# Bidirectional Mamba layer on 8 cores: light tiles convolved from the banks of sums, the gate read from PSUM, decayed matrices as moving operand in column halves

## The chip, the cores and the metric

One Trainium2 chip, all 8 of its cores. Four cores share one sequence of 2048 tokens; the batch has two sequences. Each core writes the output of its own quarter (512 tokens) and takes no data from another core. The metric is the device time of the slowest core, in microseconds (us). Engines: PE (matrix), PEld (its weight loads), DVE (vector), ACT (scalar), POOL (gpsimd), SP (DMA queue).

## The reference, cut to what matters

Everything is fp32. `HD` 64, 8 heads, state 128, chunks of 128 tokens, `d_inner` 512, `d_model` 256.

```python
def mamba2(x, ...):                         # once forward, once on the reversed sequence
    z, xBC, dt = split(x @ W_in.T)
    xBC = silu(depthwise_causal_conv(xBC, conv_w, conv_b))     # 4 taps
    xs, B, C = split(xBC)
    dt = softplus(dt + dt_bias); A = -exp(A_log)
    y = ssd(xs * dt, dt * A, B, C)          # chunked state-space scan
    y = y + D * xs
    y = y * silu(z)
    y = y * rsqrt(mean(y * y) + EPS) * norm_w
    return y @ W_out.T
# ssd, per chunk: Yd = (C B^T * L) Xd   with L = exp(segsum(A)), lower triangular
#                 state = decay * state + B^T (decay_states * Xd)
#                 Yo = exp(Acum) * (C state);   result Yd + Yo
x = x + mamba2(layernorm(x)) + reverse(mamba2(reverse(layernorm(x))))
x = x + ffn(layernorm(x))                   # activations and weights rounded to an fp6 grid, blocks of 32
```

## The kernel before

The program of every engine is written out by hand: a table `ORDER` gives, for each engine, the sequence of steps (functions) it runs, and the n-th mention of a name is call n. Engines wait on each other through semaphores; each runs its list strictly in that order.

**Light segments.** A core needs the scan state at both borders of its own segment, so it also projects the three other segments of its sequence ("light" ones, `LIGHT` = 3, 5 tiles of 128 channels each, tiles k = 0 to 14), convolves them and reduces them to states. Its own segment has 6 tiles, convolved twice, once per direction (k = 15 to 20 and 21 to 26). A projection (`project_x`, L630) makes 128 channels x 512 tokens in one of four rotating PSUM banks. For a light tile ACT then copies the raw values to SBUF (`take_x` into `rawl`, L1325), and multiplies tap 3 and adds the bias in the bank itself (`center`, L1355). DVE adds taps 1 and 2 (`tap1`, `tap2`, L1072), reading the raw copy; the last one moves the sum from the bank to SBUF. Tap 0 is a DVE op (`tap0`) on some tiles. On the others ("pooled", 12 light and 7 own) ACT multiplies it into a buffer (`tap0_mul`, L1369) and POOL adds it (`tap0_add`, L1541). `statistics`, `group_shift` and `take_lo` belong to the layernorm and the transposed input ahead of the projections.

**Light states.** `turn_lx` (transposes), `weigh` (DVE, L1101), `light_state` (PE, L768), 12 times each.

**Own chunks.** Eight steps n (4 chunks forward, then 4 backward). `front_x` transposes xs, `xs_dt` (DVE) scales it into `xd`. `front_e` builds exponents in banks 2 and 3, `decays` (ACT) takes the exp into `ee` (128 x 1024), `make_m` (DVE, L1126) multiplies in C B^T. For y: `skip` (ACT, L1401) wrote D * xs into `dx` once per direction; `diag_t` (PE, L832) transposes it into bank 6, and `diag_m` (PE, L840) adds 8 products, one per head, with the 128x128 matrix in `ee` as the stationary operand and 64 columns of `xd` moving. `from_state` (PE) puts C * state in bank 4, `decayed_yo` (DVE, L1140) scales it to SBUF, `make_y` (DVE, L1145) adds bank 6. `gate` (POOL, L1561) multiplies by silu(z), `square`, `rms_mean`, `rms_pow` find the norm, `scale_u` and `norm_u` (forward) or `make_u` (backward) apply it. `to_state` and `new_state` carry the state on. The second direction's convolutions use the space of the last light segment (`room_for`), so they start after the last `turn_lx`, and `silu_own` 1 has to follow them before steps 4 to 7 can start.

**Tail.** For each chunk `turn_u`, `out_proj` (PE), then on DVE the layernorm and the rounding (`x2_stats`, `round_...`), `turn_qd`, `ffn`, `tail_out`.

One fp32 matmul instruction stands as two MATMUL records in the profile.

Of the kernel before, what the change touches and what calls it, by code (L numbers as in the profile page):

```python
# [6 lines left out]
ALU = mybir.AluOpType  # L7
# [8 lines left out]
P = 128  # L16
BATCH = 2
SEQ = 2048
DM = 256
# [82 lines left out]
def convs_through(s):  # L102
# [9 lines left out]
        keep_warm keep_warm keep_warm keep_warm turn_xn keep_warm keep_warm turn_xn keep_warm keep_warm  # L112
        keep_warm project_half project_half project_x keep_warm project_x project_half project_half keep_warm
        keep_warm project_x turn_xn project_x keep_warm turn_xn project_x keep_warm project_x project_dt
        project_x keep_warm keep_warm keep_warm turn_xn turn_xn project_x project_x project_x project_dt
        turn_xn turn_lb turn_xn project_x project_dt turn_xn project_dt project_x turn_dt project_halo
        project_x turn_weights project_x project_x turn_lx keep_warm turn_lx project_x project_x project_x
        project_x turn_lb project_x cumulate project_x project_z project_z project_z turn_lx turn_lx
        light_state light_state light_state light_state turn_lx turn_lx turn_lb turn_parts turn_lx light_state
        turn_lx light_state turn_lx light_state light_state turn_lx turn_lx project_z turn_lx light_state  # L120
        turn_ob light_state front_x light_state light_state front_e make_g front_x front_x from_state front_x
        front_e diag_t to_state diag_m from_state to_state diag_t diag_m front_e from_state front_e diag_t
        diag_m front_e front_e diag_t to_state diag_m from_state front_x make_g turn_ob front_x from_state
        front_x diag_t to_state diag_m front_e to_state front_x diag_t from_state diag_m front_e from_state
        diag_t to_state diag_m turn_u own_rows from_state out_proj diag_t diag_m turn_u turn_u own_rows
        out_proj own_rows out_proj turn_u own_rows out_proj turn_qd keep_warm ffn keep_warm keep_warm
# [71 lines left out]
def bimamba_fp6_kernel(nc, x_light, x_halo, x_own, w_in_t, w_out_t, w_ffn, cblock, out):  # L198
# [5 lines left out]
    with ctx:  # L204
# [45 lines left out]

        space_a = sb("space_a", [P, LIGHT * JL * (PAD + SEG)])
        space_b = sb("space_b", [P, 2 * JL * SEG])
        space_o = sb("space_o", [P, 2 * JX * SEG])

# [1447 lines left out]
```

## Time and profile before

| | us |
|---|---|
| median of 3 runs (lowest, highest) | 158.58 (158.54, 159.11) |
| the profiled execution | 159.47 |
| its span on the slowest core (core 7; all: 153.9 to 157.7) | 157.7 |
| PE, DVE, ACT, POOL busy | 142.3, 129.6, 106.1, 97.3 |

The span runs from the first to the last instruction of the core; 1.8 us of the profiled execution lie outside it. Busy shares are averages over the whole program; the stretches that matter are read one by one in the rows below.

### The profile page before, as it was taken

How to read it: one execution, taken by the hardware profiler on the slowest of the kernel's cores; microseconds unless marked ns; L12 is line 12 of the kernel's file. 1: busy time of each engine (PE TensorE's matmuls, PEld its weight loads, DVE VectorE, ACT ScalarE, POOL GpSimd, SP SyncE). 2: the span in 40 equal slices, each digit the busy share in tenths (PEclk: the TensorE clock that was granted, in tenths of full speed). 3: DMA queues.
4: the chain of work that ended last, by engine and by line, in shares of the span. 5: the costliest groups of instructions: out<-in, count | busy, mean ns of one | idle time of the engine just before them, and what ended most of it. 6: DMA issues, size and time to landing. Idle time of an engine off the chain costs nothing. (4 is left out here: it accounts for less than half of the span.)

```text
span 157.7 us, 2654 instructions; the slowest of 8 cores (153.9 to 157.7 us)
## 1 busy us (share of the span) xinstructions
PE 142.3 (90%) x754; PEld 101.6 (64%) x754; DVE 129.6 (82%) x278; ACT 106.1 (67%) x171; POOL 97.3 (62%) x120
## 2 busy tenths in 40 slices
PE   7999399779998598999999998998999999998673
PEld 2459287458785387774576656773877677986441
DVE  0673799999999998965965999998479798999972
ACT  3075579998999999999887970388996523231130
POOL 5113689888955012539836664969999996736432
PEclk9999959999999999999999999999999999999999
DMA  5799940000000000000000000000000000000011
GB/s 121 173 286 338 315 164 2 4 0 2 0 0 2 4 2 0 0 0 0 5 6 5 1 0 0 6 0 2 0 4 0 0 0 4 0 0 2 2 67 67
DMA packets 2894, 6.25 MB, mean 40 GB/s; under 512 B 576, under 2 KB 1344, under 8 KB 2880
## 3 DMA queue, kind: packets, MB, share of 16 engines
q1 hardware_dynamic: 2880, 6.08, 13.0%
q8 instruction: 6, 0.10, 0.3%
q14 instruction: 8, 0.07, 0.1%
HBM read 5.51 MB, written 0.52 MB: 38 GB/s over the span
## 5 line engine op out<-in xcount | busy, mean ns | idle before, releaser
L1541 POOL TENSOR_TENSOR space_o<-space_o,tap 128x512 f32<-128x512 f32 x11 | 14.8, 1354 | 15.2 <-ACT tap L1369 12.3
L630 PE MATMUL bank<-xnh,wih 128*128 128x512 f32 (+1 forms) x50 | 20.1, 401 | 3.8 <-DVE space_o L1072 2.9
L630 PE MATMUL bank<-xnh,wil 128*128 128x512 f32 (+1 forms) x50 | 18.4, 367 | 0.0
L630 PE MATMUL bank<-xnl,wih 128*128 128x512 f32 (+1 forms) x50 | 18.3, 366 | 0.0
L840 PEld LDWEIGHTS bank<-space_x,space_a 128*128 128x128 f32 x128 | 15.3, 192 | 2.7 <-issue 2.6
L1355 ACT ACTIVATE bank<-bank,cb 128x512 f32<-128x512 f32 x21 | 15.6, 755 | 0.2
L840 PE MATMUL bank<-space_x,space_a 128*128 128x64 f32 x128 | 15.3, 273 | 0.0
L630 PEld LDWEIGHTS bank<-xnh,wih 128*128 128x128 f32 x50 | 9.8, 197 | 7.5 <-issue 6.2
L1101 DVE TENSOR_TENSOR space_x<-bank,wl 128x512 f32<-128x512 f32 x12 | 8.0, 688 | 6.3 <-PE bank L768 5.2
L1072 DVE SCALAR_TENSOR_TENSOR bank<-space_a,cb,bank 128x512 f32<-128x512 f32 x18 | 13.1, 747 | 0.1
L768 PE MATMUL bank<-space_x,btl 128*128 128x512 f32 x24 | 11.8, 599 | 0.1
L1541 POOL TENSOR_TENSOR space_b<-space_b,tap 128x512 f32<-128x512 f32 x8 | 10.2, 1291 | 2.6 <-ACT tap L1369 1.9
L1410 ACT ACTIVATE space_a<-bank 128x512 f32<-128x512 f32 x16 | 8.7, 595 | 4.6 <-PE bank L806 4.5
L1416 ACT ACTIVATE space_n<-space_a 128x512 f32<-128x512 f32 x8 | 5.0, 627 | 9.2 <-POOL space_a L1561 9.2
L1561 POOL TENSOR_TENSOR space_a<-space_a,sz 128x512 f32<-128x512 f32 x8 | 11.1, 1385 | 0.1
L630 PEld LDWEIGHTS bank<-xnl,wih 128*128 128x128 f32 x50 | 9.7, 195 | 1.6
L1072 DVE SCALAR_TENSOR_TENSOR space_o<-rawo,cb,space_o 128x512 f32<-128x512 f32 x15 | 10.6, 743 | 0.0
L1493 POOL TENSOR_TENSOR rstd<-vs,mhalf 128x2 f32<-128x2 f32 (+2 forms) x5 | 4.7, 950 | 9.2 <-DVE vs L949 9.2
L630 PEld LDWEIGHTS bank<-xnh,wil 128*128 128x128 f32 x50 | 9.7, 195 | 0.9
L1325 ACT ACTIVATE space_a<-bank 128x512 f32<-128x512 f32 x15 | 9.0, 599 | 1.8 <-PE bank L630 1.7
L1126 DVE SCALAR_TENSOR_TENSOR space_a<-space_a,bank 128x1024 f32<-128x1024 f32 x8 | 9.7, 1213 | 0.2
L942 DVE BATCH_NORM_STATS2 stats<-space_x 128x6 f32<-128x256 f32 x12 | 4.3, 414 | 6.0 <-DMA space_x<-x_light 6.0
(215 smaller groups left out, 406.3 us busy)
## 6 DMA issues: line engine op xcount, KB each, us to landing
space_x<-x_light SPq DMA_DIRECT2D x2, 512.0 KB, 10.1
cb<-cblock SPq DMA_DIRECT2D x1, 640.0 KB, 10.8
space_o<-w_in_t SPq DMA_DIRECT2D x1, 520.0 KB, 11.2
space_x<-x_light SPq DMA_DIRECT2D x2, 256.0 KB, 4.2
space_o<-w_in_t SPq DMA_DIRECT2D x1, 512.0 KB, 7.6
xo<-x_own SPq DMA_DIRECT2D x1, 512.0 KB, 11.6
wo<-w_out_t SPq DMA_DIRECT2D x1, 512.0 KB, 9.9
out<-space_a SPq DMA_DIRECT2D x4, 128.0 KB, 1.8
```

The source lines that it names most:

```text
L630: done = pe.matmul(place, left[a](kk), right[b](kk), start=(at == 0), stop=(at == len(pairs) - 1))
L768: pe.matmul(state_bank[:], btl[:, s % 2, t, :], xd[:, i % 2, :], start=(t == 0), stop=(t == Q - 1)).then_inc(light_done, 1)
L840: last = pe.matmul(yd_bank[:, h * HD:(h + 1) * HD], ee[:, n % 2, h * P:(h + 1) * P], xd[:, n % 2, h * HD:(h + 1) * HD], start=False, stop= ...
L1072: v.scalar_tensor_tensor(sum_out(k, which), raw_of(k, shift_of(k, which)), tap_weight(k, which), sum_in(k), ALU.mult, ALU.add).then_inc(do ...
L1101: v.tensor_tensor(heads(xd[:, i % 2, :]), heads(x_bank(i)[:]), over_heads(wl[:, i * HEADS:(i + 1) * HEADS]), ALU.mult).then_inc(lx_taken, 1)
L1126: v.scalar_tensor_tensor(heads(ee[:, n % 2, :], P), heads(ee[:, n % 2, :], P), 1.0, g_bank[:, cols].unsqueeze(1).to_broadcast([P, HEADS, P ...
L1325: a.activation(to, proj_bank(k)[:], ACT.Copy).then_inc(x_taken, 1)
L1355: a.activation(proj_bank(k)[:], proj_bank(k)[:], ACT.Identity, scale=tap_weight(k, PAD), bias=c("conv_b", k, 1)).then_inc(act_center_made, 1)
L1410: a.activation(ee[:, n % 2, half * DI:(half + 1) * DI], e_bank(half)[:], ACT.Exp).then_inc(e_taken, 1)
L1416: a.activation(junk, yy[:, n % 2, :], ACT.Square, accum_out=ssq[:, n % 2:n % 2 + 1]).then_inc(sq_done, 1)
L1541: g_.tensor_tensor(conv_of(k), conv_of(k), tap[:, i % 2, :], ALU.add).then_inc(pool_conv_done, 1)
L1561: g_.tensor_tensor(yy[:, n % 2, :], yy[:, n % 2, :], sz[:, chunk(n), :], ALU.mult).then_inc(gated, 1)
```

## The change

1. **Light tiles without raw copies.** `take_x` of the 15 light tiles and the buffer `rawl` are gone. `center` copies only the last 3 columns of the bank (`tails`), for pooled tiles multiplies tap 0 from the bank into `tap` (4 buffers instead of 2), and writes tap 3 plus bias straight to SBUF. The DVE taps read the bank and add in SBUF. The first 3 outputs of a light segment, which need the tails of the one before, are added by new small POOL steps (`edge_sums`, `edge_add`).
2. **y is summed in the bank of `from_state`.** `skip` is now done per step n: ACT writes D * xs, not transposed, into bank 1 (4 pieces of 128 x 128). `diag_m` adds to it with the operands swapped: `xd` (128 x 64) is stationary, the 128 columns of `ee` move, and the even heads write partitions 0 to 63, the odd ones 64 to 127. In the built program these matmuls have a tile of 128 x 64 at column 0 or 64; all others have 128 x 128 at 0. `take_yt` (ACT) copies bank 1 to `yT`; `turn_y` (PE, 4 transposes) adds it to the bank of `from_state`, which `decayed_yo` has scaled in place. That bank alternates between 4 and 6. `prime_yt` is one matmul of zeros, once.
3. **Gate on DVE.** `gate` reads the bank of the sum and multiplies by silu(z); `make_y` and the POOL `gate` are gone.
4. **New order of steps** on all four engines; 21 instead of 25 `keep_warm`.

```diff
-        rawl, _ = cut(space_a, 0, LIGHT, JL, PAD + SEG)
+        light_bank = lambda i: banks[i % 2]
+        x_bank, yt_bank = banks[0], banks[1]
+        y_bank = lambda n: banks[(4, 6)[n % 2]]
...
-            def diag_t(n):
...
             def diag_m(n):
                 pe.wait_ge(xd_done, n + 1)
                 pe.wait_ge(m_done, n + 1)
+                pe.wait_ge(skip_made, n + 1)
+                take(yt_bank, yt_taken, n + 1)
                 for h in range(HEADS):
-                    last = pe.matmul(yd_bank[:, h * HD:(h + 1) * HD], ee[:, n % 2, h * P:(h + 1) * P],
-                                     xd[:, n % 2, h * HD:(h + 1) * HD],
-                                     start=False, stop=(h == HEADS - 1), skip_group_check=True)
+                    j, side = divmod(h, P // HD)
+                    last = pe.matmul(yt_bank[side * HD:(side + 1) * HD, j * P:(j + 1) * P], xd[:, n % 2, h * HD:(h + 1) * HD],
+                                     ee[:, n % 2, h * P:(h + 1) * P], start=False, stop=(h == HEADS - 1), skip_group_check=True)
+                last.then_inc(yt_ready, 1)
+
+            def turn_y(n):
+                pe.wait_ge(yt_taken, n + 1)
+                pe.wait_ge(t_done, n + 1)
+                for j in range(JI):
+                    last = pe.matmul(y_bank(n)[:, j * P:(j + 1) * P], yT[:, n % 2, j * P:(j + 1) * P], ident,
+                                     start=False, stop=(j == JI - 1), is_transpose=True, skip_group_check=True)
                 last.then_inc(yd_ready, 1)
...
             def one_tap(k, which, before, done):
+                dve.wait_ge(*before)
+                if in_light(k):
+                    taken, added = light_tap(k, which)
+                    v.scalar_tensor_tensor(added, taken, tap_weight(k, which), added, ALU.mult, ALU.add).then_inc(done, 1)
+                    return
...
+            def gate(n):
+                dve.wait_ge(yd_ready, n + 1)
+                dve.wait_ge(z_taken, Q)
                 output_used(dve, n - 2)
-                v.tensor_tensor(heads(yy[:, n % 2, :]), heads(yo_bank[:]), at_head(EC, n), ALU.mult).then_inc(t_done, 1)
-
-            def make_y(n):
...
+                v.tensor_tensor(yy[:, n % 2, :], y_bank(n)[:], sz[:, chunk(n), :], ALU.mult).then_inc(y_done, 1)
...
+                if in_light(k):
+                    s, j = CONVS[k]
+                    act.wait_ge(x_projected, k + 1)
+                    room_for(act, k)
+                    a.activation(tails[:, s, j, :], proj_bank(k)[:, SEG - PAD:SEG], ACT.Copy).then_inc(x_taken, 1)
+                    if k in POOLED:
+                        n = convs_before(k, True)
+                        need(act, pool_conv_done, n - 3)
+                        a.activation(tap[:, n % 4, 0:SEG - PAD], light_tap(k, 0)[0], ACT.Copy,
+                                     scale=tap_weight(k, 0)).then_inc(tap0_made, 1)
+                    a.activation(conv_of(k), proj_bank(k)[:], ACT.Identity, scale=tap_weight(k, PAD),
+                                 bias=c("conv_b", k, 1)).then_inc(act_center_made, 1)
...
+                for j in range(JI):
+                    last = a.activation(yt_bank[:, j * P:(j + 1) * P], cvo[:, direction(n), j, cols], ACT.Copy,
+                                        scale=c("dskip", direction(n) * JI + j, 1))
+                last.then_inc(skip_made, 1)
...
+            def take_yt(n):
+                act.wait_ge(yt_ready, n + 1)
+                need(act, yd_ready, n - 1)
+                a.activation(yT[:, n % 2, :], yt_bank[:], ACT.Copy).then_inc(yt_taken, 1)
...
-        statistics dve_normalise dve_normalise statistics dve_normalise dve_normalise weight_low take_lo
+        statistics dve_normalise statistics dve_normalise weight_low dve_normalise dve_normalise take_lo
```

DVE, about 15 us into the program: the statistics of the second light segment, the first taps and the shift. `space_b<-` is the convolved tile in SBUF. Before:

```order
L942 BN_STATS stats<-space_x 128x6 x4
L946 BN_AGGR mv<-stats 128x2 x4
L949 TENSOR_SCALAR vs<-mv 128x4
L957 SCALAR_TENSOR_TENSOR shift<-mv,rstd 128x4
L1072 SCALAR_TENSOR_TENSOR bank<-space_a,cb,bank 128x512 x2
```

Now:

```order
L957 BN_STATS stats<-space_x 128x6 x4
L961 BN_AGGR mv<-stats 128x2 x4
L964 TENSOR_SCALAR vs<-mv 128x4
L1086 SCALAR_TENSOR_TENSOR space_b<-bank,cb,space_b 128x510
L1086 SCALAR_TENSOR_TENSOR space_b<-bank,cb,space_b 128x511
L972 SCALAR_TENSOR_TENSOR shift<-mv,rstd 128x4
```

Tap 1 and tap 2 of tile 0 now stand ahead of the shift, and right behind one another.

PE, own chunks, around step 4 (backward, the first of its direction). Before (L832 `diag_t`, L824 `to_state`, L840 `diag_m`, L803 and L806 `front_e`, L793 `front_x`, L816 `from_state`):

```order
L832 MATMUL bank6<-cb,dx 128x128 x4
L824 MATMUL bank5<-space_x,bto 128x512
L840 MATMUL bank6<-space_x,space_a 128x64 x8
L803 MATMUL bank2<-er,cT 128x512
L806 MATMUL bank2<-negmask,identb 128x512
L803 MATMUL bank3<-er,cT 128x512
L806 MATMUL bank3<-negmask,identb 128x512
L824 MATMUL bank5<-space_x,bto 128x512
L793 MATMUL bank1<-cb,space_o 128x128 x4
L832 MATMUL bank6<-cb,dx 128x128 x4
```

Now (L848 `diag_m`, L856 `turn_y`, L831 `to_state`, L823 `from_state`, L800 `front_x`, L810 and L813 `front_e`):

```order
L848 MATMUL bank1<-space_a,space_x 64x128 x8
L831 MATMUL bank5<-space_x,bto 128x512
L823 MATMUL bank6<-st,space_o 128x512
L800 MATMUL bank0<-cb,space_o 128x128 x4
L856 MATMUL bank4<-cb,yT 128x128 x4
L810 MATMUL bank2<-er,cT 128x512
L813 MATMUL bank2<-negmask,identb 128x512
L810 MATMUL bank3<-er,cT 128x512
L813 MATMUL bank3<-negmask,identb 128x512
L848 MATMUL bank1<-space_a,space_x 64x128 x8
```

The four transposes stood ahead of `diag_m` of their own step; now they follow it, with other steps between, and the second `diag_m` waits for ACT to have emptied bank 1.

ACT, own chunks, steps 4 to 6. Before (L1410 `decays`, L1416 `square`, L1421 `scale_u`):

```order
L1410 ACTIVATE space_a<-bank3 128x512
L1416 ACTIVATE space_n,ssq<-space_a 128x512
L1421 ACTIVATE space_b<-space_a,rr 128x512
L1410 ACTIVATE space_a<-bank2 128x512
L1410 ACTIVATE space_a<-bank3 128x512
L1416 ACTIVATE space_n,ssq<-space_a 128x512
```

Now (L1449 `decays`, L1443 `take_yt`, L1455 `square`, L1460 `scale_u`, L1436 `skip`):

```order
L1449 ACTIVATE space_a<-bank3 128x512
L1443 ACTIVATE yT<-bank1 128x512
L1455 ACTIVATE space_n,ssq<-space_a 128x512
L1460 ACTIVATE space_b<-space_a,rr 128x512
L1436 ACTIVATE bank1<-space_o,cb 128x128 x4
L1449 ACTIVATE space_a<-bank2 128x512
L1449 ACTIVATE space_a<-bank3 128x512
```

Between two `decays` ACT now has a copy of bank 1 and four small writes into it besides `square` and `scale_u`.

## Rows read from the trace of the kernel before

**Rows 1.** Busy time of each engine in four stretches; the first line names the columns

```profile
core 7: us, PE busy (x) PEld busy (x) DVE busy (x) ACT busy (x) POOL busy (x), PEclk, DMA share, GB/s
14.80:65.10 50.30, 43.05 (x217) 33.49 (x216) 48.12 (x119) 46.26 (x78) 29.32 (x32) 0.97 0.14 46
65.10:84.10 19.00, 18.54 (x88) 12.01 (x87) 13.30 (x23) 16.36 (x19) 11.67 (x13) 1.00 0.01 3
84.10:143.80 59.70, 58.21 (x348) 42.55 (x347) 52.33 (x84) 36.03 (x62) 46.61 (x53) 1.00 0.01 1
143.80:157.70 13.90, 8.94 (x39) 5.66 (x39) 9.61 (x35) 2.09 (x6) 4.98 (x8) 1.00 0.11 39
```

**Rows 2.** Waits from 84.1 to 143.8: us in total, times, longest

```profile
PE bank L816 <- DVE st L1135: 0.6, 1, 0.6
...
DVE space_a L1140 <- ACT space_b L1421: 3.4, 2, 2.4
...
ACT space_n L1416 <- POOL space_a L1561: 9.2, 4, 4.7
```

**Rows 3.** Timeline of DVE: start us, us, engine line op, tiles, xcount [idle before <-releaser]

```profile
17.82 0.16 DVE L957 SCALAR_TENSOR_TENSOR shift<-mv,rstd 128x4 f32<-128x4 f32 x1 [1.12 <-POOL rstd L1493]
...
36.58 0.75 DVE L1072 SCALAR_TENSOR_TENSOR bank<-space_a,cb,bank 128x512 f32<-128x512 f32 x1
37.43 0.75 DVE L1072 SCALAR_TENSOR_TENSOR space_b<-space_a,cb,bank 128x512 f32<-128x512 f32 x1
38.09 0.68 DVE L1255 SCALAR_TENSOR_TENSOR space_o<-space_o 128x512 f32<-128x512 f32 x1
```

**Rows 4.** Timeline of PE

```profile
62.17 1.00 PE L732 MATMUL bank<-asb,cb 128*128 128x32 f32 x8
63.01 0.41 PE L733 MATMUL bank<-asb,cb 128*128 128x64 f32 x2
...
127.04 1.02 PE L824 MATMUL bank<-space_x,bto 128*128 128x512 f32 x2
127.90 1.89 PE L840 MATMUL bank<-space_x,space_a 128*128 128x64 f32 x16
...
117.78 1.90 PE L840 MATMUL bank<-space_x,space_a 128*128 128x64 f32 x16
119.51 0.38 PE L803 MATMUL bank<-er,cT 128*128 128x512 bf16 x1
```

**Rows 5.** Groups of instructions, PE and PEld: busy us, mean ns | idle before

```profile
L840 PEld LDWEIGHTS bank<-space_x,space_a 128*128 128x128 f32 x128 | 15.3, 192 | 2.7 <-issue 2.6
...
L840 PE MATMUL bank<-space_x,space_a 128*128 128x64 f32 x128 | 15.3, 273 | 0.0
```

**Rows 6.** ACT: five groups, then two rows of its timeline

```profile
L1325 ACT ACTIVATE space_a<-bank 128x512 f32<-128x512 f32 x15 | 9.0, 599 | 1.8 <-PE bank L630 1.7
...
L1401 ACT ACTIVATE dx<-space_o,cb 128x512 f32<-128x512 f32 x8 | 5.1, 710 | 0.0
...
L1305 ACT ACTIVATE rawo<-bank 128x3 f32<-128x3 f32 x2 | 0.2, 177 | 0.0
...
L1416 ACT ACTIVATE space_n<-space_a 128x512 f32<-128x512 f32 x8 | 5.0, 627 | 9.2 <-POOL space_a L1561 9.2
...
L1421 ACT ACTIVATE space_b<-space_a,rr 128x512 f32<-128x512 f32 x4 | 2.9, 714 | 0.0
...
64.38 0.69 ACT L1318 ACTIVATE rawo<-space_a,cb 128x5 f32<-128x5 f32 x3
...
86.04 2.55 ACT L1401 ACTIVATE dx<-space_o,cb 128x512 f32<-128x512 f32 x4
```

**Rows 7.** Groups of DVE and POOL

```profile
L1145 DVE TENSOR_TENSOR space_a<-bank,space_a 128x512 f32<-128x512 f32 x8 | 5.5, 686 | 0.4 <-PE bank L840 0.2
...
L1561 POOL TENSOR_TENSOR space_a<-space_a,sz 128x512 f32<-128x512 f32 x8 | 11.1, 1385 | 0.1
...
L1519 POOL TENSOR_TENSOR rs<-cs,pc 128x64 f32<-128x64 f32 x1 | 0.3, 307 | 0.0
```

More of the change, by code:

```diff
@@ L117 @@
[L117 to L126, printed above, removed]
@@ new lines @@
+        project_z project_z project_z turn_lx turn_lx light_state light_state light_state light_state turn_lx
+        turn_lb turn_lx turn_parts turn_lx light_state turn_lx light_state light_state turn_lx turn_lx
+        light_state turn_lx turn_lx project_z light_state light_state front_e light_state make_g front_x
+        light_state prime_yt turn_ob front_e diag_m front_e front_x to_state from_state front_e front_x diag_m
+        turn_y from_state to_state front_x diag_m front_e from_state turn_y front_e to_state diag_m turn_y
@@ L413, in bimamba_fp6_kernel @@
         LATER_STEPS = 3 + Q - 1
+        POOLED_LIGHT = sum(CONVS[k][0] < LIGHT for k in POOLED)
         ROWS = P // Q
@@ L893, in _ @@
                         turn_lb=turn_lb, turn_lx=turn_lx, light_state=light_state, turn_ob=turn_ob, make_g=make_g,
-                        front_x=front_x, front_e=front_e, from_state=from_state, to_state=to_state, diag_t=diag_t,
-                        diag_m=diag_m, turn_u=turn_u, out_proj=out_proj, own_rows=own_rows, turn_qd=turn_qd, ffn=ffn,
+                        front_x=front_x, front_e=front_e, from_state=from_state, to_state=to_state, prime_yt=prime_yt, diag_m=diag_m,
+                        turn_y=turn_y, turn_u=turn_u, out_proj=out_proj, own_rows=own_rows, turn_qd=turn_qd, ffn=ffn,
                         keep_warm=keep_warm)
@@ L1311, in light_pad @@
                 act.wait_ge(cb_loaded, 16)
-                a.activation(rawl[:, i + 1, :, 0:PAD], ends(i), ACT.Copy, scale=c("same", i, 1)).then_inc(light_pads, 1)
+                a.activation(heads_of[:, i], ends(i), ACT.Copy, scale=c("same", i, 1)).then_inc(light_pads, 1)
             def own_back(i):
@@ L1442, in _ @@
                         tap0_mul=tap0_mul, silu_light=silu_light, silu_own=silu_own, take_lb=take_lb,
[L1443 removed]
+                        first_state=first_state, take_ob=take_ob, skip=skip, take_yt=take_yt, decays=decays, square=square, scale_u=scale_u,
                         take_uT=take_uT, take_x2=take_x2, take_xdT=take_xdT)
```

246 lines of the change are left out of this document (131 added, 115 removed).

## The prediction

> **What bounds the kernel now.** I read the waits first, then the busy time by stretch, since the shares over the whole program mix stages with different limits. Four stretches matter [rows 1].
>
> From 14.8 to 65.1 us (layernorm, projections, light convolutions) DVE is busy 48.1 of 50.3 us. ACT is nearly as full (46.3), PE is not (43.1, and it pads with `keep_warm`). DVE is the bound, and the one wait of DVE inside this stretch is 1.12 us for the shift, behind POOL's rstd [rows 3]. From 65.1 to 84.1 (light states) PE is busy 18.5 of 19.0 and DVE only 13.3: PE is the bound. From 84.1 to 143.8 (own chunks up to the last output projection) PE is busy 58.2 of 59.7, DVE 52.3, POOL 46.6, ACT 36.0. PE's largest wait there is 0.6 while DVE waits 3.4 on ACT's `scale_u` and ACT 9.2 on POOL's gate [rows 2]; those engines wait because the step itself is paced by PE. After 143.8 come 13.9 us of rounding, last transposes and `ffn`, which the change does not touch. A busy PE need not be a PE at its peak, so I checked the spacing of its passes: 16 passes of `diag_m` take 119.51 - 117.78 = 1.73 us, then `front_e` follows with no gap, and two passes of `to_state` take 0.86 [rows 4]. The engine is really full, at the 2.4 GHz level (granted clock 1.00) [rows 1].
>
> **First stretch: light tiles without raw copies.** ACT loses 15 copies of 599 ns, 9.0 us, and gains 15 copies of 3 columns at about 0.18 us (L1305), 2.7 us [rows 6]: 6.3 less. The 12 tap-0 products move into `center` and cost the same. DVE's taps keep number and width (510 or 511 columns for 512) and read PSUM instead of SBUF; the old taps already read PSUM or SBUF for their other operand at the same 0.75 us [rows 3]. POOL gains 12 small instructions for the edges, about 0.3 us each by L1519 [rows 7], 3.6 us, on an engine busy 29.3 of 50.3; `silu_light` waits for them, 0.3 us late, and DVE has other taps meanwhile. Since DVE is the bound, ACT's relief gives nothing by itself here. If ACT were late with a `center`, DVE would wait for it; with 6.3 us less to do than when it kept up, I count nothing.
>
> What the order gives: two taps now stand ahead of the shift, so the 1.12 us wait is filled. A tap right behind the tap it depends on costs more: from 36.58 to 37.43 is 0.85 us, where the next, independent one follows after 0.66 [rows 3]. Of such pairs at tap 1 and tap 2 the new order has three where the old had one; 2 x 0.2 = 0.4. Net: 0.7 us earlier. It is a true shift: the light states wait for DVE's last taps and weights.
>
> **Second stretch.** PE's content is the same 12 transposes, 12 states and the z projections, in nearly the same order. It shifts by the 0.7 us and gains nothing more. POOL's and ACT's earlier finish of the last light segment lies beside it.
>
> **Third stretch: the own chunks.** Work per engine, before and after:
>
> DVE: 8 `make_y` (686 ns, one PSUM and one SBUF operand) become 8 `gate` of the same form [rows 7]. `decayed_yo` keeps its form. Sum 0, so 52.3 us stays.
>
> POOL: 8 gates of 1385 ns go, 11.1 us less [rows 7]. ACT's 9.2 us of waits for them [rows 2] go with them. The new path from `diag_m` to `square` is `take_yt` 0.6, `turn_y` 0.4, `gate` 0.7; before it was `make_y` 0.7 and the POOL gate 1.4. About 0.3 us shorter, on a path that is not the bound; counted at nothing.
>
> ACT: loses `dx` (5.1 us), gains 8 `take_yt` at 0.6 (L1325's form), 4.8, and 32 pieces of 128 columns. No row shows a piece. Bounds: three pieces of 5 columns with a scale take 0.69 us, 0.23 each, four of 512 columns 2.55, 0.64 each [rows 6]. A line between them gives 0.33 for 128 columns, nearer the small end; 32 x 0.33 = 10.6. ACT goes from 36.0 to 46.3 us in a stretch of over 55: not the bound by volume.
>
> PE: `turn_y` costs what `diag_t` cost (4 transposes each). The priming matmul is at most 0.4. The point is `diag_m`. Now its 16 passes are paced by the weight load: 8 passes with only 32 moving columns also need 0.84 us (62.17 to 63.01), 0.105 each, against 0.108 for 64 columns [rows 4]. After the swap a load has 64 columns, so by my estimate half of 0.105, and a pass moves 128 columns: a quarter of the 0.43 of 512, 0.107. In sequence that is 16 x 0.107 = 1.71, no gain at all. But neighbouring heads now use different halves of the array's columns. If the second pass of one head runs beside the first of the next, a head costs 0.107 and a step 8 x 0.107 + 0.11 = 0.97. No row of this trace has a half tile, so both ends stand: 0.97 to 1.71. I take 0.97, because the passes write different partitions and hold different weights, and because today's trace shows PE overlapping whatever it can: 128 loads of 192 ns and 128 multiplies of 273 ns both fit in the time of one of them [rows 5]. Saved: 8 x (1.73 - 0.97) = 6.1 us.
>
> Against it stands the change between full and half tiles, twice a step. A lone pass lasts 0.273 where a stream spaces them at 0.108 [rows 4, 5]; if the array has to run empty at a change, it costs the difference, 0.165. 16 x 0.165 = 2.6 us; the lower bound is 0.
>
> The Trainium skill has a sentence on each. "TensorEngine Tiling (Array Packing)", Key Properties, says tiles work independently and that changing the tiling mode drains the engine; its Performance Considerations recommend this very swap where the moving side has 64 columns or fewer. By it the sum is the one taken here; no row of this case shows it yet.
>
> PE after: 58.2 - 6.1 + 2.6 + 0.4 = 55.1, still above DVE's 52.3. With the 1.5 us it lost before (59.7 - 58.2) the stretch is 56.6, 3.1 shorter.
>
> **Sum.** 0.7 + 0.0 + 3.1 + 0.0 = 3.8 us. The profiled execution took 159.47, its span 157.7; the median is 158.58, 0.9 lower. I forecast 159.47 - 3.8 = 155.7 for an execution like that one, and 158.58 - 3.8 = **154.8** for the median.
>
> **Rivals.**
>
> *DVE becomes the bound.* If changes of tile cost nothing, PE needs 52.5 and the engines are level; DVE's 52.3 plus 1.5 makes 53.8, 5.9 shorter, and the time 158.58 - 0.7 - 5.9 = 152.0. With DVE's filled gaps at best 151. For it: DVE's 3.4 us of waits are ACT's and POOL's doing, and that path is relieved. Against: two engines at 95% rarely mesh.
>
> *The halves don't overlap.* `diag_m` stays at 1.71. With the cost of the changes PE has 58.2 + 2.6 + 0.4, plus 1.5: 62.7, 3.0 longer, less 0.7: 160.9. Without it 158.3. For it: a head's own two passes share a half, and order is strict. The change would then not do what it says.
>
> *Slower: ACT's loop on bank 1.* There is one bank for the transposed sum. For each step ACT must write it (`skip`, 1.3), PE add to it (0.97 and the two changes, 1.3), ACT copy it (0.6), and between copy and next write stand `square` (0.63) and `scale_u` (0.71) [rows 6]: 4.5 us. A backward step now takes (127.90 - 117.78) / 2 = 5.06 [rows 4]. The forecast has 5.06 - 0.76 + 0.33 = 4.63 for it, so the loop fits by a hair. At 0.64 us for a piece, the upper bound, `skip` is 2.6 and the loop 5.8; eight steps at 5.8 - 5.06 over the present ones give 158.58 - 0.7 + 5.9 = 163.8. The loop equals today's step at (5.06 - 4.5) / 4 + 0.33 = 0.47 us a piece; from 0.5 the kernel is slower than before, and at 0.55 it takes 158.58 - 0.7 + 8 x 0.32 = 160.4.
>
> *Weight loads laid open.* If a load could not run beside a multiply of the other half, a pass would cost 0.053 + 0.107 and a step 2.56: PE 58.2 + 6.6 + 2.6 + 0.4 + 1.5 = 69.3, and the time 167.5. Today's loads overlap multiplies on the same rows [rows 5], which speaks against. The Trainium skill, "TensorE: Matmul & The Clock Gate", Part 3, The mechanism, says a load overlaps a running multiply only where the row group differs; here all heads use the same 128 rows, so by that rule this case would come. The trace does not bear it out for full tiles.
>
> **Chances.** Forecast (153.3 to 156.5) 0.56; DVE as bound (151 to 153.3) 0.12; no overlap (158.3 to 160.9) 0.15; ACT's loop (158.5 to 163.8) 0.14; loads laid open 0.03. A measurement of this kernel tells about 0.5% from no change, 157.8 to 159.4. Faster by more: 0.56 + 0.12 and 0.03 for the mildest forms of the slow cases, 0.71. Within: 0.12, from the lower ends of the second and third rival. Slower: 0.17. The range 151.0 to 160.5 leaves out the upper parts of the last three cases, some 0.15.
>
> **What would show each step.** `diag_m`: first pass to the next step's first in about 1.0 to 1.3 us and not 1.7, with starts of neighbouring heads' passes closer than 0.107. Change of tile: a gap of about 0.16 before and after. `skip`: four pieces in 1.3 us. DVE: no 1.1 us gap at 16.7. ACT: some 40 us busy up to 65 instead of 46, and some 45 in the chunks. PE at `diag_m` should wait for no ACT line; if rows with L848 or L856 waiting on `skip` or `take_yt` sum to over 3 us, the third rival holds. New waits of DVE on `center` in the first stretch would make the 0.7 wrong.

## The result and the profile after

| | before | after |
|---|---|---|
| median of 4 runs (lowest, highest), us | 158.59 (158.54, 159.11) | 162.61 (161.56, 163.45) |
| span of the profiled execution, slowest core | 157.7 | 159.7 |
| spans of its other cores | 153.9 to 156.5 | 158.8 to 159.5 |

Ratio 1.023, interval 1.018 to 1.028: 4.0 us slower, where I had forecast 3.8 faster. The measured time lies outside the range (151.0 to 160.5).

The busy time by stretch of the changed kernel, core 2, answers to [rows 1]:

```profile
core 2: us, PE busy (x) PEld busy (x) DVE busy (x) ACT busy (x) POOL busy (x), PEclk, DMA share, GB/s
14.80:65.10 50.30, 42.48 (x219) 32.24 (x219) 47.02 (x117) 41.64 (x79) 29.82 (x40) 1.00 0.13 44
65.10:84.10 19.00, 18.09 (x86) 11.71 (x85) 13.67 (x24) 14.81 (x18) 12.31 (x19) 1.00 0.01 2
84.10:143.80 59.70, 55.43 (x351) 35.81 (x351) 50.08 (x84) 43.50 (x93) 34.08 (x43) 0.97 0.01 2
143.80:159.70 15.90, 10.19 (x40) 6.45 (x38) 9.94 (x35) 2.08 (x6) 5.24 (x10) 0.89 0.10 34
```

PE's busy time in the own chunks did shrink, 58.2 to 55.4, about the 55.1 of the forecast, though 4.3 us of it now pass at a lower clock (below), so the work shrank by more. The stretch did not. Its start, in PE's timeline (L775 `light_state`, L810 and L813 `front_e`, L791 `make_g`):

```profile
84.15 1.88 PE L775 MATMUL bank<-space_x,btl 128*128 128x512 f32 x4
89.15 0.54 PE L810 MATMUL bank<-er,cT 128*128 128x512 bf16 x1 [3.11 <-DMA er<-cT]
...
90.76 1.92 PE L775 MATMUL bank<-space_x,btl 128*128 128x512 f32 x2
92.46 1.15 PE L791 MATMUL bank<-space_o 128*128 128x128 f32 x8
```

Two small stretches of the same core, then SP's row of the `er` transfers and DVE's next row:

```profile
86.00:89.20 3.20, 0.09 (x2) 0.08 (x2) 3.20 (x6) 0.95 (x1) 0.22 (x1) 1.00 0.03 5
89.20:93.50 4.30, 4.30 (x15) 2.39 (x16) 0.35 (x1) 2.51 (x4) 2.23 (x2) 0.60 0.00 0
```

```profile
78.99 8.78 SPq L606 DMA_DIRECT2D er<-cT  x12
```

```profile
93.72 1.22 DVE L1145 SCALAR_TENSOR_TENSOR space_a<-space_a,bank 128x1024 f32<-128x1024 f32 x1 [4.17 <-PE bank L791]
```

`front_e` 0 now stands ahead of `light_state` 10, `make_g` 0 and `front_x` 0. It needs `er` (with rows of the sums `cT`, an operand of its passes), which twelve small transfers fill, issued one behind another for 8.8 us. PE stands still for 3.1 us, then runs at a granted clock of 0.60 for 4.3 us: the two passes of `light_state` 10 take 1.70 us where they take 0.86 at full rate, so PE was at the lower of its two levels, 1.2 instead of 2.4 GHz. Everything behind waits, DVE 4.17 us.

That is half of the story. The cores have to be read side by side. First `weigh` (start of the light states on DVE) on the fastest and the slowest core of the kernel before, then of the one after:

```profile
core 4 of [0, 1, 2, 3, 4, 5, 6, 7], span 153.9 us
64.36 1.29 DVE L1101 TENSOR_TENSOR space_x<-bank,wl 128x512 f32<-128x512 f32 x2
...
core 7 of [0, 1, 2, 3, 4, 5, 6, 7], span 157.7 us
68.16 1.29 DVE L1101 TENSOR_TENSOR space_x<-bank,wl 128x512 f32<-128x512 f32 x2
```

```profile
core 2 of [0, 1, 2, 3, 4, 5, 6, 7], span 159.7 us
68.28 1.29 DVE L1120 TENSOR_TENSOR space_x<-bank,wl 128x512 f32<-128x512 f32 x2
...
core 3 of [0, 1, 2, 3, 4, 5, 6, 7], span 159.0 us
70.66 1.29 DVE L1120 TENSOR_TENSOR space_x<-bank,wl 128x512 f32<-128x512 f32 x2
```

The page shows the slowest core, and in the kernel before that was one whose light input came late (DVE waited 6.0 us for it, 3.4 on core 4). The median of the eight cores is 65.4 us before and 69.3 after: the first stretch lost 3.9 us on a typical core and 2.5 on the latest one. I had read both from slowest cores, 68.16 and 68.28, and would have called it unchanged. Four marks, as medians over the eight cores, carry the rest of this document. Two of them, `front_e` 0 and `diag_m` 0, do not stand in the same place of both orders, so only the sum of the three middle columns, first `weigh` to last `out_proj`, holds the same steps in both, but for two passes of a projection:

| us | first `weigh` | to `front_e` 0 | to `diag_m` 0 | to last `out_proj` | to the end |
|---|---|---|---|---|---|
| before | 65.4 | 20.0 | 6.3 | 49.3 | 13.9 |
| after | 69.3 | 20.9 | 5.9 on three cores, 7.5 to 7.6 on five | 47.1 | 14.5 to 14.7, 16 on two cores |

Two rows of `diag_m` in the changed kernel, with what follows each, and its groups (answering to [rows 4, 5]), and of ACT `skip` and `take_yt`:

```profile
102.26 1.09 PE L848 MATMUL bank<-space_a,space_x 128*64 128x128 f32 x16
103.29 0.65 PE L856 MATMUL bank<-cb,yT 128*128 128x128 f32 x4
...
106.03 1.09 PE L848 MATMUL bank<-space_a,space_x 128*64 128x128 f32 x16
107.05 0.39 PE L810 MATMUL bank<-er,cT 128*128 128x512 bf16 x1
```

```profile
L848 PE MATMUL bank<-space_a,space_x 128*64 128x128 f32 x128 | 8.8, 278 | 0.5 <-ACT bank L1436 0.3 <-issue 0.2
...
L848 PEld LDWEIGHTS bank<-space_a,space_x 128*64 128x64 f32 x128 | 6.9, 136 | 3.1 <-issue 3.1
```

```profile
L1436 ACT ACTIVATE bank<-space_o,cb 128x128 f32<-128x128 f32 x32 | 10.0, 366 | 2.7 <-PE bank L837 2.3
...
L1443 ACT ACTIVATE yT<-bank 128x512 f32<-128x512 f32 x8 | 4.7, 593 | 2.3 <-PE bank L848 2.3
```

Sixteen half-tile passes take 1.03 us where sixteen full-width ones took 1.73 [rows 4].

The end, PE's last rows after (L894 `turn_qd`, L630 `keep_warm`, L902 `ffn`):

```profile
149.92 0.81 PE L630 MATMUL bank<-idle 128*128 128x512 bf16 x3
152.69 0.44 PE L894 MATMUL bank<-cb,space_a 128*128 128x128 f32 x2 [1.96 <-POOL space_a L1662]
152.96 0.59 PE L630 MATMUL bank<-idle 128*128 128x512 bf16 x2
153.39 0.38 PE L894 MATMUL bank<-cb,space_a 128*128 128x128 f32 x2
153.69 3.37 PE L902 MATMUL bank<-wqt,space_a 128*128 128x256 f32 x8
```

DVE now rounds the last two chunks in pairs, so POOL gets chunk 2 later; PE waits 1.96 us, and the last eight `ffn` passes take 3.37 us on this core, 1.97 on the six cores that kept the full clock, 1.89 in the kernel before, where that wait was 0.61 us.

### The profile page after: what moved, and what is told of

Read it like the earlier page. It is cut to its first block and busy times, and to the rows that moved or that the text cites. A ratio compares the mean times of both kernels' runs of the same rounds, so it can differ in the third digit from the quotient of the medians.

```text
span 159.7 us, 2644 instructions; the slowest of 8 cores (158.8 to 159.7 us)
## 1 busy us (share of the span) xinstructions
PE 138.2 (87%) x751; PEld 93.0 (58%) x751; DVE 128.0 (80%) x278; ACT 107.6 (67%) x203; POOL 86.2 (54%) x123
## 5 line engine op out<-in xcount | busy, mean ns | idle before, releaser
L1086 DVE SCALAR_TENSOR_TENSOR space_b<-bank,cb,space_b 128x510 f32<-128x510 f32 (+2 forms) x22 | 15.7, 737 | 0.8 <-ACT space_b L1381 0.7
L775 PE MATMUL bank<-space_x,btl 128*128 128x512 f32 x24 | 12.6, 635 | 0.1
L1436 ACT ACTIVATE bank<-space_o,cb 128x128 f32<-128x128 f32 x32 | 10.0, 366 | 2.7 <-PE bank L837 2.3
L1449 ACT ACTIVATE space_a<-bank 128x512 f32<-128x512 f32 x16 | 8.7, 591 | 3.5 <-PE bank L813 3.4
L810 PE MATMUL bank<-er,cT 128*128 128x512 bf16 x16 | 6.5, 407 | 3.1 <-DMA er<-cT 3.1
L848 PE MATMUL bank<-space_a,space_x 128*64 128x128 f32 x128 | 8.8, 278 | 0.5 <-ACT bank L1436 0.3
L1613 POOL TENSOR_TENSOR space_x<-space_x,coef 128x512 f32<-128x512 f32 x6 | 6.3, 1046 | 5.3 <-DVE space_x L1138 4.4
L1581 POOL TENSOR_TENSOR space_b<-space_b,tap 128x509 f32<-128x509 f32 x8 | 8.7, 1102 | 0.7 <-DVE space_b L1086 0.7
L823 PE MATMUL bank<-st,space_o 128*128 128x512 f32 x16 | 8.5, 611 | 0.5 <-DVE st L1154 0.3
L848 PEld LDWEIGHTS bank<-space_a,space_x 128*64 128x64 f32 x128 | 6.9, 136 | 3.1 <-issue 3.1
L1086 DVE SCALAR_TENSOR_TENSOR space_o<-bank,cb,space_o 128x510 f32<-128x510 f32 (+2 forms) x11 | 8.0, 737 | 0.9 <-ACT space_o L1381 0.9
```

The source lines that it names most:

```text
L775: pe.matmul(state_bank[:], btl[:, s % 2, t, :], xd[:, i % 2, :], start=(t == 0), stop=(t == Q - 1)).then_inc(light_done, 1)
L823: pe.matmul(y_bank(n)[:], cvo[:, direction(n), JC, cols], st[:, direction(n), n % 2, :], start=True, stop=False, skip_group_check=True).th ...
L848: last = pe.matmul(yt_bank[side * HD:(side + 1) * HD, j * P:(j + 1) * P], xd[:, n % 2, h * HD:(h + 1) * HD], ee[:, n % 2, h * P:(h + 1) * ...
L1086: v.scalar_tensor_tensor(added, taken, tap_weight(k, which), added, ALU.mult, ALU.add).then_inc(done, 1)
L1436: last = a.activation(yt_bank[:, j * P:(j + 1) * P], cvo[:, direction(n), j, cols], ACT.Copy, scale=c("dskip", direction(n) * JI + j, 1))
L1449: a.activation(ee[:, n % 2, half * DI:(half + 1) * DI], e_bank(half)[:], ACT.Exp).then_inc(e_taken, 1)
```

## The experiments

The theory after the traces: the column halves work; three things outside them lose more: the first stretch, the wait for the `er` transfers, the end. Three rivals to it: A, DVE sets the time in any case; B, the loss lies in the first stretch and the end alone; C, the first `weigh` is late only because the light input was.

| run | median, us | ratio (interval) | first `weigh` |
|---|---|---|---|
| front_back | 160.08 | 1.008 (1.004, 1.012) | 68.2 |
| warm | 162.35 | 1.019 (1.014, 1.024) | 68.7 |
| four | 159.22 | 1.000 (0.997, 1.003) | 68.6 |
| apart | 165.33 | 1.040 (1.033, 1.047) | 68.6 |
| before_four | 158.41 | 0.998 (0.995, 1.002) | 65.7 |
| own_twelve | 159.67 | 1.011 (1.005, 1.016) | 65.6 |
| own_four | 156.56 | 0.988 (0.984, 0.993) | 65.8 |
| own_four_apart | 158.99 | 1.002 (0.999, 1.006) | 65.9 |
| form_old_order_four | 156.62 | 0.989 (0.983, 0.995) | 66.9 |
| new_order_own_tile | 158.97 | 1.002 (0.999, 1.006) | 68.8 |
| raw_new_order_four | 166.07 | 1.047 (1.043, 1.052) | 73.0 |
| order_dve | 166.90 | 1.051 (1.044, 1.058) | 76.9 |
| order_pe_act | 162.69 | 1.026 (1.020, 1.032) | 72.7 |
| tail_four | 160.91 | 1.014 (1.010, 1.018) | 69.4 |
| own_four_tail | 155.09 | 0.980 (0.975, 0.984) | 65.2 |
| form_four_tail | 156.18 | 0.984 (0.979, 0.990) | 66.8 |

Ratios are to the kernel before, run on the same chip. The last column is the median over the eight cores of one profiled execution.

### The chain of transfers

**front_back.** `-front_e light_state make_g front_x light_state` `+light_state make_g front_x light_state front_e` (PE's order).

> The changed kernel with one step moved on PE: front_e(0) stands behind light_state(11), as in the kernel before, instead of ahead of light_state(10), make_g(0) and front_x(0). Theory (the wait for the twelve er transfers was put in front of work that needed none of it): PE does that work from about 86 to 89 us while the transfers land, front_e(0) still runs at about 89.2 but at granted clock 1.00, and everything from there on is 3 to 4 us earlier; 162.6 falls to about 159. Rival A (DVE, which has the taps of the own convolutions to do by then, sets the time in any case): under 1 us, 161.6 or more. Rival B (the loss lies in the first stretch and the tail): the same.

1.023 went to 1.008. In its trace `light_state` 10 starts at 89.25, `front_e` 0 at 92.38 at full rate with no wait. Between `front_e` 0 and `diag_m` 0 now lie 4.4 us. The time is 1 us above the 159 expected, and PE has a new wait, for ACT's `skip`:

```profile
96.79 1.09 PE L849 MATMUL bank<-space_a,space_x 128*64 128x128 f32 x16 [1.88 <-ACT bank L1437]
```

Rivals A and B had no more than 1 us for this edit, and it brought 2.5: they fall.

**warm.** `-light_state light_state front_e` `+light_state light_state keep_warm (x14) front_e`.

> The changed kernel with 14 keep_warm matmuls (some 0.21 us each, 3.0 us) on PE right ahead of front_e(0), in its 3.1 us of waiting for the er transfers. Nothing is computed earlier. If the fall of the granted clock to 0.60 from 89.2 to 93.5 us is part of the price, these passes run in about 2.6 us instead of 4.3 and the time falls by 1.5 to 2, to about 161. If it costs nothing (cores 1, 3 and 7 show 1.00 there and end no earlier), the time stays at 162.6 within 0.5.

Half a result. PE's row in its trace:

```profile
87.30 3.18 PE L632 MATMUL bank<-idle 128*128 128x512 bf16 x14
90.59 0.38 PE L812 MATMUL bank<-er,cT 128*128 128x512 bf16 x1
```

The passes behind it are at full rate, and on the median core `diag_m` 0 starts at 95.4 instead of 97.4 (0.6 of it is an earlier first `weigh`). But the slowest core ends as late as in the changed kernel, with its last eight `ffn` passes taking 2.81 us: the fall of the clock is now at the end, on five of the eight cores (15.9 to 16.2 us from the last `out_proj`), where the changed kernel has two. The time moved by less than the measurement tells.

**four.**

```diff
-                for p in range(3):
-                    row = er[t * ROWS + 3 * HEADS + p:t * ROWS + 3 * HEADS + p + 1].rearrange("r h d l -> r (h d l)")
-                    sums = cT[t * ROWS + p * HEADS:t * ROWS + (p + 1) * HEADS, :, t, :]
-                    sy.dma_start(row, sums).then_inc(er_loaded[t], 16)
+                rows = er[t * ROWS + 3 * HEADS:t * ROWS + 3 * HEADS + 3].rearrange("r h d l -> r (h d l)")
+                sums = cT[t * ROWS:t * ROWS + 3 * HEADS, :, t, :]
+                sy.dma_start(rows, sums).then_inc(er_loaded[t], 16)
...
-                    pe.wait_ge(one, 3 * 16)
+                    pe.wait_ge(one, 16)
```

> The changed kernel with the sums going to er in four transfers of three rows each instead of twelve of one row; same bytes, same order of steps. Theory: SP issues one about every 0.75 us, so the chain of 8.8 us becomes about 3, er is there near 83.5 us, PE waits nowhere for it, its clock stays at 1.00, and the time falls by 4 to 5 us, to about 158. Rival (the chain goes by rows or packets, not by transfers): the last row lands at about 89 as before and the time stays within 0.5 us.

```profile
81.31 3.18 SPq L606 DMA_DIRECT2D er<-cT  x4
```

```profile
88.20 0.38 PE L810 MATMUL bank<-er,cT 128*128 128x512 bf16 x1
```

The chain goes by transfers: 3.2 us instead of 8.8, the wait is gone, and 2.3% of the time with it (3.4 us by the medians, 1 less than expected). From the first `weigh` to the last `out_proj` it is 70.7 us instead of 75.5, 4.8 less; part of that is lost again at the end, where six of the eight cores now take 16.0 to 16.2 us, against two in the changed kernel.

**before_four.** The same edit on the kernel before.

> The kernel before, with er in four transfers instead of twelve. There PE reaches front_e(0) at 88.17 on the slowest core with no idle time before it, behind light_state(11). Theory (the chain of transfers was hidden before and was laid open by the new order): the same time, 158.6 to 159.1, ratio 1.000 within 0.003. Rival (it was just on the edge, or the transfers delay something else): 1 us or more faster; then the chain was no loss of the change alone.

No difference that can be measured. The chain as it was, on core 7 of the kernel before:

```profile
77.35 8.77 SPq L599 DMA_DIRECT2D er<-cT  x12
```

It starts 9.2 us behind the first `weigh` and `front_e` 0 follows 20.0 us behind it, without a wait. In the changed kernel it starts 10.7 us behind (core 2) and PE is ready for `front_e` 0 after 17.8. The chain was covered before; it was the new order that laid it open.

### The own part alone

**own_four.** The code of the kernel before for the light tiles, its order up to the first light states, then the new code and order; four transfers.

> Only the own part of the change: the light tiles keep their raw copies, and every engine keeps the order of the kernel before up to the first light states (the last four of PE's light segment 0, DVE's fourth weigh, ACT's third silu_light, POOL's fill_er); from there on the new order, with the column halves, take_yt and DVE's gate; er in four transfers as in the run of that name. Theory: on the median core the first weigh came at 65.4 us before and at 69.3 after, so the first stretch has lost some 3 us instead of gaining 0.7. Then this kernel is about 3 us below the run with four transfers (159.2), at about 156, and beats the kernel before by some 1.5%. Rival (the later first weigh is how late the light input came in those executions): 159 to 160, the same as with four transfers or slower by the 0.7 I had counted.

0.988, and the first `weigh` is back at 65.8 us. Faster than the kernel before by 1.2%. Rival C falls.

**own_twelve.** The same with twelve transfers.

> The run own_four with er in twelve transfers again: the own part of the change alone, front_e(0) still ahead of light_state(10). If the two causes (first stretch, chain of transfers) add up, it costs what the changed kernel lost against the run with four transfers, 3.4 us: 156.6 + 3.4 = 160.0, and PE waits some 3 us at front_e(0). If they overlap (light work late, so the transfers look late), it stays below 158.

```profile
87.22 0.58 PE L808 MATMUL bank<-er,cT 128*128 128x512 bf16 x1 [3.05 <-DMA er<-cT]
```

1.011: the chain costs 2.3% here too. Own part -1.2%, first stretch +1.2% (four against own_four) and chain +2.3% (the changed kernel against four) make the measured +2.3%. As differences along one row of kernels they must; what own_twelve adds is that the chain costs the same with the old first stretch as with the new one.

### The column halves

**apart.** In the changed kernel, `-for h in range(HEADS):` `+for h in (*range(0, HEADS, 2), *range(1, HEADS, 2)):` in `diag_m`.

> The changed kernel with the heads of diag_m in the order 0 2 4 6 1 3 5 7: passes of one column half stand next to each other, so neighbours no longer use different halves; same passes, same sizes. Theory (a pass of one half runs beside a pass of the other): a step of diag_m goes from 1.03 us back to about 1.7, eight steps cost 5 us more and the time is about 167. Rival (the passes are faster because a load has only 64 columns, not because halves run side by side): 1.0 to 1.1 us a step and no change in the time.

**own_four_apart.** The same edit on own_four.

> The run own_four with the heads of diag_m in the order 0 2 4 6 1 3 5 7, so that neighbours use the same column half. Prices the column halves in a kernel that loses nothing elsewhere: 16 passes at 1.7 instead of 1.03 us, 8 steps, 5.4 us of PE. If PE is the bound all through the own chunks, the time is 156.6 + 5.4 = 162.0. In the changed kernel the same edit cost only 2.7; if DVE and ACT are nearly as late as PE there, it costs 3 here too, about 159.6.

```profile
101.37 1.58 PE L845 MATMUL bank<-space_a,space_x 128*64 128x128 f32 x16
102.88 0.39 PE L807 MATMUL bank<-er,cT 128*128 128x512 bf16 x1
```

A step takes 1.51 us, against 1.03 with neighbours in different halves: same passes, same sizes, so passes of different halves do run side by side. I had expected 1.7. That is 8 x 0.48 = 3.8 us of PE, and the time moved 2.7 us in the changed kernel and 2.4 here. From `diag_m` 0 to the last `out_proj` it is 50.2 us on the median core in both runs, against 47.1 in the changed kernel and 47.3 in own_four: 3.1 and 2.9 more. The rest went into PE's idle time, which falls from 1.5 us in own_four to 0.4. PE is the bound for about three quarters of it.

### The first stretch

**raw_new_order_four.** own_four with every engine in the new order; ACT's raw copy put right ahead of each light `center`, its product right behind.

> The run of the own part alone with four transfers, but all engines in the new order in the first stretch too: ACT makes each raw copy right ahead of its center and each product for tap 0 right behind it (the product's buffer is four deep, as in the changed kernel), so ACT has its 9 us of copies again. Tells what of the first stretch's loss is the order and what is the light tiles' new form. If the new order by itself costs the 3 us: about 159 or, with the fuller ACT, more. If the form does (a center that writes the sum's own tile and so waits for the weights): about 156, like the own part alone.

166.1, worse than both cases: with the copies back, ACT cannot keep this order (DVE waits 2.6 us for centers and 3.4 for `take_hi`). The run does not separate order from form.

**form_old_order_four.**

```diff
-            return cvl[:, s] if s < 2 else cvo[:, 1, 0:JL]
+            return cvl[:, s] if s < 2 else cv2[:]
...
-            if s in (LIGHT - 1, LIGHT):
+            if s == LIGHT:
```

`cv2` lies in the part of `space_a` that only the tail uses. All engines have the old order up to the first light states.

> The run with four transfers, with the light tiles in their new form (taps and products straight from PSUM, edge sums on POOL) but in the order of the kernel before up to the first light states. For this the third light segment gets a tile of its own, since in its present place its first center would have to wait for the weights. ACT has its 6.3 us of relief in full. If the new order is what lost some 3 us in the first stretch, the first weigh comes at 65 to 66 us on the median core and the time is that of the run own_four, 156.6, or a little less. If the form itself costs (centers that wait for PSUM and for the products' buffer, DVE's taps held up by them), the first weigh comes at 67 or later and the time is 158 to 159.5.

This one does. With each core's own wait for the light input taken off (DVE's waits on `x_light`, summed), the first `weigh` comes at 60.9 us in the kernel before, 61.0 in own_four, 62.1 here, 65.0 with the whole new order (four): 1.1 us are the form's, 3.0 the order's. A part comes back, since the way to `front_e` 0 is 17.6 us here and in four and 18.3 in own_four; the time equals own_four's.

**order_dve** and **order_pe_act.** form_old_order_four with the named engines in the new order.

> The run form_old_order_four (156.6, first weigh at 66.9 on the median core) with DVE alone in the new order, PE, ACT and POOL in the old one up to the first light states. If DVE's order is what costs (a tap right behind the tap of the same tile that it needs, and taps whose center ACT has not made yet), the first weigh comes at 69 to 70 and the time is 159. If DVE only follows the centers and projections of ACT and PE, it comes at 67 to 67.5 and the time stays within 0.7 us.

> The run form_old_order_four with PE and ACT in the new order, DVE and POOL in the old one. If the late projections and centers cost (in the changed kernel ACT's take_weights came at 54.5 us instead of 47.2), the first weigh comes at 69 or later and the time is 159 or more. If DVE's order is the cause, it stays at 67 and the time at 156.6 to 157.3.

Both are far worse than the whole new order. In order_dve DVE waits for ACT's centers and for the transposed dt (PE's `turn_dt`):

```profile
DVE space_b L1087 <- ACT space_b L1382: 8.6, 4, 5.6
DVE sp L1000 <- PE bank L717: 3.4, 1, 3.4
```

The four lists are made for each other, and the loss cannot be put on one of them.

**new_order_own_tile.** The whole new order, third segment in its own tile.

> The run with four transfers (159.2), whole new order, with the third light segment in a tile of its own, so that its first center does not wait for the weights to be turned. In the trace DVE waited 0.86 us for that center at 45.3 us. ACT's order has that center late in any case, so I expect the wait to stay and the time within 0.4 us of 159.2. If the place in memory is what holds it, the first weigh comes 1 us or more earlier and the time is 158.

1.002, like four. The place in memory is not the cause.

### The end

**tail_four.** four, and on DVE, POOL and PE the old order of the rounding.

> The run with four transfers, and from the last chunks' rounding on the order of the kernel before on DVE, POOL and PE (each chunk's round_back, round_magic, round_tie, round_add, round_sub ahead of the next one's). Theory: the 1.96 us of PE's wait for POOL's dequant_mul(2) in the changed kernel, 0.61 before, goes, the last eight ffn passes run at granted clock 1.00 instead of 0.75 to 0.83 on the cores where it fell, and the time is 0.6 to 1.5 us below 159.2: about 158. Rival: the tail is paced by DVE's own sum of rounding steps, the order moves the waits only, within 0.3 us.

Missed: 1.014, slower. PE now waits 1.2 us ahead of the last `turn_u` and 1.9 at the first `turn_qd`, and from `diag_m` 0 to the last `out_proj` it takes 48.2 us, 1.1 more than in four. The likely reason, not tested, is that the old list was made for the old arrival of chunks.

**own_four_tail.**

```diff
- round_inv tail_out round_inv round_div round_back round_exp round_div round_magic round_exp round_magic
- round_tie round_tie round_add round_add round_sub round_sub tail_out round_back dequant_last ...
+ round_inv round_div round_inv round_exp round_back round_magic round_div round_tie round_exp round_add
+ round_magic round_sub tail_out round_tie round_back round_add round_sub tail_out dequant_last ...
- keep_warm keep_warm keep_warm turn_qd keep_warm keep_warm turn_qd ffn ffn
+ keep_warm keep_warm keep_warm keep_warm turn_qd keep_warm ffn turn_qd keep_warm ffn
```

> The run own_four with another end: DVE no longer does the last two chunks' rounding in pairs, round_sub(2) stands four small steps ahead of where it was; PE has ffn(2) ahead of turn_qd(3), and one keep_warm more ahead of turn_qd(2). In own_four the last out_proj starts 2.7 to 3.9 us earlier than before, but from there to the end it takes 14.6 us at full clock and 16.0 on the cores whose last eight passes run at the lower clock, against 13.8 before. Theory: PE waits 2.0 us for POOL's dequant_mul(2), idles, and the clock falls. With the new end: 13.9 to 14.2 us on all cores, the time 1 to 2 us below own_four, about 155. Rival (DVE's rounding sum sets the end, and the clock falls all the same): within 0.4 of own_four.

```profile
143.77 1.03 PE L627 MATMUL bank<-idle 128*128 128x512 bf16 x4
145.60 0.44 PE L891 MATMUL bank<-cb,space_a 128*128 128x128 f32 x2 [0.80 <-POOL space_a L1618]
145.88 0.38 PE L627 MATMUL bank<-idle 128*128 128x512 bf16 x1
146.61 1.10 PE L899 MATMUL bank<-wqt,space_a 128*128 128x256 f32 x4 [0.35 <-ACT space_a L1459]
```

The wait is 0.80 us and every core has a mean clock of 0.996 or more; in own_four five of eight cores took 3.0 to 3.7 us for the last eight passes. From the last `out_proj` to the end it is 15.3 us on each core: not the 13.9 to 14.2 expected, even longer than own_four at full clock (14.6), but no core has 16. So what the end gained is the clock's, not a shorter list, and the first `weigh` was 0.6 us earlier besides. The edit shortens the wait and adds a `keep_warm` ahead of it at once; which of the two held the clock is not separated. 155.09 us, ratio 0.980: the lowest median, 2% below the kernel before. Against own_four the gain is not quite clear of noise, since the two intervals meet at 0.984.

**form_four_tail.**

> All parts that helped together: the new form of the light tiles in the old order (third segment in its own tile), er in four transfers, the column halves, and the new end of own_four_tail. form_old_order_four and own_four were equal (156.6), own_four_tail came to 155.1. If the end's gain adds to it, 155 or slightly under, ratio to the kernel before 0.975 to 0.98.

0.984, not the 0.975 to 0.98 expected, and the same as own_four_tail within the intervals. Here too no core loses its clock at the end (15.0 to 15.1 us from the last `out_proj`). The raw copies' removal brings nothing that can be measured.

## Why the prediction was wrong, by its own steps

- **First stretch, -0.7: wrong, in size and sign.** The 1.12 us wait for the shift did go (taps at 15.68, shift at 17.12), and dependent taps behind one another cost little. But the step counted only the waits that go. "If ACT were late with a `center`, ... I count nothing" was the failing sentence: ACT had 41.6 us of work, as forecast (40), and still its results came late, since the order puts them late. DVE waits 0.67, 0.59 and 0.86 us for it:

```profile
17.94 0.75 DVE L1086 SCALAR_TENSOR_TENSOR space_b<-bank,cb,space_b 128x510 f32<-128x510 f32 x1 [0.67 <-ACT space_b L1381]
...
38.00 0.69 DVE L991 TENSOR_TENSOR xnl<-bank,xnh 128x512 fp32r<-128x512 f32 x1 [0.59 <-ACT xnh L1317]
...
45.30 0.75 DVE L1086 SCALAR_TENSOR_TENSOR space_o<-bank,cb,space_o 128x510 f32<-128x510 f32 x1 [0.86 <-ACT space_o L1381]
```

  These are 2.1 us, against the 1.1 that was saved; where the rest of the 3.9 us of the median core goes inside the lists was not settled. In time the stretch costs 1.2% (four against own_four), about 2 us. The section on what would show each step had named new waits on `center`.
- **Second stretch, 0: wrong.** "Nearly the same order, gains nothing" passed over steps that had moved. `take_parts` stands one `weigh` later, and `front_e` 0 stands ahead of `light_state` 10. Neither the twelve transfers that `take_parts` releases nor the wait that they end was in the sum. It costs 2.3%, 3.4 us from four to the changed kernel: the largest miss in time, and without it the kernel is level with the one before (1.000).
- **Third stretch, -3.1: right in mechanism, one term mis-sized.** `diag_m` takes 1.03 us a step (forecast 0.97, both with the change of tile 1.30). The term that missed is the change of tile: it costs about 0.1 us a step and not 0.33. `skip` is 1.25 us a step (1.3), `take_yt` 0.59, ACT 43.5 us (46.3). So PE has 8 x 0.70 = 5.6 us less to do in `diag_m`, where the forecast, the changes of tile counted, had 3.5. The marks do not show this directly: from `diag_m` 0 to the last `out_proj` 49.3 became 47.1 us, but in the new order three `front_x`, one `from_state`, one `to_state` and one step's transposes that stood ahead of `diag_m` 0 now follow it. On core 7 before and core 2 after, between these marks:

```profile
94.51:143.80 49.29, 47.80 (x297) 36.25 (x296) 42.97 (x71) 26.66 (x48) 39.11 (x46) 1.00 0.01 1
...
96.71:143.79 47.08, 46.21 (x317) 31.18 (x318) 41.70 (x73) 36.93 (x82) 29.68 (x40) 1.00 0.01 1
```

  PE runs 317 passes there instead of 297 and is still busy 46.2 of 47.1 us, DVE 41.7. From the first `weigh` to the last `out_proj`, with nearly the same steps in both, it is 75.6 us before, 71.5 in own_four and 70.7 in four: 4.1 to 5.0 us shorter where no chain is in the way, more than the 3.1 forecast. These figures hold the reordering too, and how much of them is the halves' alone was not run; what the halves bring against the same passes kept apart is the 2.4 to 2.7 us above.
- **Tail, 0: wrong.** "Which the change does not touch" holds for the work, not for the order. 13.9 became 14.5 to 14.7 us at full clock and 16 where the clock falls.
- **Rivals.** No overlap of halves: refuted by apart. ACT's loop on bank 1: PE waits 0.3 us for `skip` in all. Weight loads laid open: refuted; a step was to take 2.56 us by it and takes 1.03, 8.2 us for 128 loads of 136 ns and 128 passes of 278 ns. The Trainium skill, "TensorE: Matmul & The Clock Gate", Part 3, The mechanism, has a load overlap only where the row group differs; all heads here use the same rows, and the trace disagrees. DVE as bound: not so; DVE is idle 5.4 us between the two marks and PE 0.9.
- **The rival that came true was missing:** a moved step that lays a covered chain of transfers open.

## What to carry to other kernels

When a change brings new lists of steps, cost every wait of every step that has moved, the small ones too: for each, ask what it needs that is still under way where it now stands, and what it lets go later. A chain of transfers is covered or not by a few microseconds of work put ahead of it; cut it in number first. Put marks where the same steps lie between them in both kernels. And compare cores by their median before concluding from the slowest one, which may be slow for a reason of its own.

## What was not expected of the hardware

- Transfers issued one behind another on SP's queue cost by their number: twelve of 4 KB took 8.78 us, four of 12 KB 3.18 us, 0.73 and 0.80 each.
- The same pause of PE, 3.11 to 3.13 us on all eight cores, was followed by a fall of the clock on five and by none on three. Core 0 and core 3 of the changed kernel, the rows of `light_state` 10 and `make_g` behind it:

```profile
90.97 1.46 PE L775 MATMUL bank<-space_x,btl 128*128 128x512 f32 x2
92.23 1.92 PE L791 MATMUL bank<-space_o 128*128 128x128 f32 x8
```

```profile
92.42 1.02 PE L775 MATMUL bank<-space_x,btl 128*128 128x512 f32 x2
93.28 1.05 PE L791 MATMUL bank<-space_o 128*128 128x128 f32 x8
```

  Work that is done on eight cores pays for the worst of them, so a pause costs what it costs on the unlucky core. With 0.80 us of pause at the end and one more `keep_warm` ahead of it (own_four_tail) no core lost its clock, with 1.98 (own_four) five did. Where one pause was filled or removed, the clock fell at the end on more cores instead: on two of eight in the changed kernel, on five in warm and six in four.
- Two half-width tiles at different columns run side by side without anything done for it: 0.064 us a pass, against 0.094 with neighbours in the same half and 0.108 at full width.
